# One band product for two batches, moved beside layer 1, and a new order of VectorE's work

## What was changed

The band product takes the row sums of two batches at once (two columns). It goes into layer 1 two batches after the pair's first, behind its second input chunk; for the last pair it goes into layer 3 of batch 7, behind the first chunk. Its output moves from the bank of the transposes to free columns of the low rank's bank, so the transposes no longer wait for a gate, while the low rank of each odd batch now waits for both gates of its pair. ScalarE evaluates two gates one after the other, ahead of the next copy of x2; VectorE opens both in one instruction. VectorE's order changes around that: the row sums of batches 1 and 3 come earlier, h is lowered ahead of the next batch's row sum, and the result of an even batch comes later within its round, behind the lowering of x2T and of half a weight.

```diff
--- before.py
+++ after.py
@@ -85,8 +85,9 @@
         ps_l0 = [[bank[0], bank[1], bank[2], bank[3]], [bank[4], bank[7], bank[5], bank[0]]]
         ps_low = bank[6]
         ps_l1, ps_l3 = [bank[1], bank[2]], [bank[3], bank[7]]
-
-        ps_x2T, ps_conv = bank[4], bank[4]
+        ps_x2T = bank[4]
+
+        ps_conv = bank[6][:, S:S + B]
 
         x_first_loaded, x_rest_loaded = sems("x_first_loaded", 2), sems("x_rest_loaded", 2)
         x_pair_loaded, w0_first_loaded = sems("x_pair_loaded", 2), sem("w0_first_loaded")
@@ -376,7 +377,7 @@
                 nc.scalar.copy(x2T_hi[:, b % 2, :], ps_x2T[:, :]).then_inc(x2T_hi_ready, 1)
 
             def gate_rows(b):
-                act.wait_ge(conv_done, b + 1)
+                act.wait_ge(conv_done, b // 2 + 1)
                 if b == 0:
                     act.wait_ge(inv_length_ready, 1)
                 nc.scalar.activation(gate[:, b:b + 1], ps_conv[:, b:b + 1], ACT.Sigmoid, scale=inv_length[:, b:b + 1]).then_inc(gate_ready, 1)
@@ -422,11 +423,13 @@
                 raise_x2T(b)
                 if 0 < b and b + 2 < B:
                     raise_w1(b + 2, 1)
+                if b % 2 == 1:
+                    gate_rows(b - 1)
+                    gate_rows(b)
                 if b + 1 < B:
                     copy_x2(b + 1)
                 if b == 0:
                     raise_x1T(1, 2)
-                gate_rows(b)
                 raise_h3(b)
                 if b == 0:
                     raise_x1T(1, 3)
@@ -510,9 +513,10 @@
                 nc.vector.scalar_tensor_tensor(out=masked[:, :], in0=position[:, :], scalar=length[:, b:b + 1], in1=x2[b % 2],
                                                op0=ALU.is_lt, op1=ALU.mult, accum_out=row_sum[:, b:b + 1]).then_inc(row_sum_ready, 1)
 
-            def open_gate(b):
-                dve.wait_ge(gate_ready, b + 1)
-                nc.vector.tensor_scalar(gate_plus_1[:, b:b + 1], gate[:, b:b + 1], 1.0, None, ALU.add).then_inc(gate_plus_ready, 1)
+            def open_gates(b):
+
+                dve.wait_ge(gate_ready, b + 2)
+                nc.vector.tensor_scalar(gate_plus_1[:, b:b + 2], gate[:, b:b + 2], 1.0, None, ALU.add).then_inc(gate_plus_ready, 2)
 
             def result(b, cols):
                 dve.wait_ge(gate_plus_ready, b + 1)
@@ -584,38 +588,36 @@
             lower_w3(3)
             lower_w1(2, 0)
             lower_h3(0)
-            open_gate(0)
             lower_w1(2, 1)
+            sum_x2(1)
             lower_x1T(1, 1)
-            sum_x2(1)
             lower_x2T(1)
+            lower_w1(3, 0)
+            open_gates(0)
             result(0, slice(0, D))
-            lower_w1(3, 0)
             lower_h3(1)
-            open_gate(1)
             lower_w1(3, 1)
             sum_x2(2)
             lower_x1T(1, 2)
             lower_x2T(2)
             lower_w1(4, 0)
             lower_h3(2)
+            sum_x2(3)
             lower_x1T(1, 3)
-            open_gate(2)
             lower_w1(4, 1)
             result(1, slice(0, D))
-            sum_x2(3)
             for b in range(3, B):
-                if b < B - 1:
+                if b % 2 == 0:
                     result(b - 1, slice(0, D))
                 lower_x2T(b)
-                if b == B - 1:
-                    result(b - 1, slice(0, D))
                 if b + 2 < B:
                     lower_w1(b + 2, 0)
+                if b % 2 == 1:
+                    open_gates(b - 1)
+                    result(b - 1, slice(0, D))
+                lower_h3(b)
                 if b + 1 < B:
                     sum_x2(b + 1)
-                lower_h3(b)
-                open_gate(b)
                 if b + 2 < B:
                     lower_w1(b + 2, 1)
             for cols in HALVES:
@@ -725,6 +727,8 @@
                     nc.tensor.matmul(ps, hi[:, c, rows], w1_lo[b % 4][:, c, :], start=False, stop=False)
                     if c == after_first:
                         transpose_x2(b - 1)
+                    if c == 1 and b >= 2 and b % 2 == 0:
+                        convolve(b - 2)
                 for c in range(C):
                     last = nc.tensor.matmul(ps, lo[:, c, rows], w1_hi[b % 4][:, c, :], start=False, stop=(c == C - 1))
                 last.then_inc(l1_done, 1)
@@ -735,17 +739,17 @@
                     pe.wait_ge(x1T_lo_ready, C + 1)
                 else:
                     pe.wait_ge(x2T_lo_ready, b)
-                    pe.wait_ge(gate_ready, b)
                 for c in range(C):
                     last = nc.tensor.transpose(ps_x2T[:, c * P:(c + 1) * P], x2[b % 2][:, c * P:(c + 1) * P], identity)
                 last.then_inc(x2T_done, 1)
 
             def convolve(b):
-                pe.wait_ge(row_sum_ready, b + 1)
+
+                pe.wait_ge(row_sum_ready, b + 2)
                 if b == 0:
                     pe.wait_ge(band_step, TAPS)
-                pe.wait_ge(x2T_lo_ready, b + 1)
-                nc.tensor.matmul(ps_conv[:, b:b + 1], band[:, :], row_sum[:, b:b + 1], start=True, stop=True).then_inc(conv_done, 1)
+                pe.wait_ge(h3_lo_ready, b + 1)
+                nc.tensor.matmul(ps_conv[:, b:b + 2], band[:, :], row_sum[:, b:b + 2], start=True, stop=True).then_inc(conv_done, 1)
 
             def layer3(b, between):
                 ps, hi, lo = ps_l3[b % 2][:, :], x2T_hi[:, b % 2, :], x2T_lo[:, b % 2, :]
@@ -759,8 +763,9 @@
                         pe.wait_ge(w3_lo_ready, c + 1)
                     nc.tensor.matmul(ps, hi[:, tokens(c)], w3_hi[:, c, :], start=(c == 0), stop=False)
                     nc.tensor.matmul(ps, hi[:, tokens(c)], w3_lo[:, c, :], start=False, stop=False)
+                    if c == 0 and b == B - 1:
+                        convolve(B - 2)
                     if c == 1:
-                        convolve(b)
                         low_rank3(b, hi, lo)
                 between()
                 for c in range(C):
@@ -772,6 +777,8 @@
             def low_rank3(b, hi, lo):
                 pe.wait_ge(a3_lo_ready, b + 1)
                 pe.wait_ge(x2T_lo_ready, b + 1)
+                if b % 2 == 1:
+                    pe.wait_ge(gate_ready, b + 1)
                 if b == 0:
                     pe.wait_ge(h0_lo_ready, 2)
                 else:
```

## What the kernel has to compute

```python
x = x + x @ W0.T + bias0 + (x @ A0[id0].T) @ B0[id0].T       # layer 0, rank 16
x = x + x @ W1[id1].T                                        # layer 1, a weight per batch
# layer 2: a gate per token
mask = (arange(512) < length[:, None])
y    = (x * mask[:, None, :]).sum(-1) / length[:, None]      # row sum over features
gate = sigmoid(conv1d(y, conv_w, 5 taps, padding 2))         # along the 128 tokens
x = x + x * gate[:, :, None]
x = x + x @ W3.T + bias3 + scale[id3] * (x @ A3[id3].T) @ B3[id3].T   # layer 3, rank 16
```

## Where the time went without the edit

| what | us |
|---|---|
| median of 3 runs (lowest, highest) | 98.24 (98.17, 99.07) |
| the profiled execution's own time | 98.18 |
| its span | 96.4 |
| TensorE busy | 90.0 (93%) |
| VectorE, ScalarE, GpSimd busy | 71.1, 54.5, 53.5 |
| store of batch 1 issued, then load of batch 6's weight (start) | 61.64, 62.75 |
| ScalarE idle ahead of raising that weight's first half at 67.89, released by GpSimd | 2.34 |
| last x1T_lo on VectorE (start, duration); layer 1 of batch 4 on TensorE (start) | 59.01, 0.75; 60.34 |

### Its profile

The page is one execution under the profiler, slowest core; times in us unless marked ns, Lnnn a source line. Parts: engine busy times, 40 slices in busy tenths (PEclk is TensorE's granted clock), DMA queues, the critical chain, the costliest instruction groups (busy, mean ns, idle before and its releaser), DMA issues. The chain is left out here.

```text
span 96.4 us, 1712 instructions
## 1 busy us (share of the span) xinstructions
PE 90.0 (93%) x529; PEld 75.6 (78%) x529; DVE 71.1 (74%) x122; ACT 54.5 (57%) x100; POOL 53.5 (56%) x66
## 2 busy tenths in 40 slices
PE   5995999999999999899999999999998999999950
PEld 4794978888888888688888888888886888888820
DVE  0434969996999939999996966999389998534430
ACT  6112769805999974948667458541786643244200
POOL 2021491070288989328999963702699999705000
PEclk9999999999999999999999999999999999999996
DMA  1969999999960698993007830079998042200203
GB/s 43 232 184 402 389 399 401 260 388 399 391 228 10 156 336 225 417 401 132 7 19 211 314 130 0 24 202 308 383 333 319 0 138 94 109 7 0 109 0 109
DMA packets 8942, 19.78 MB, mean 205 GB/s; under 512 B 998, under 2 KB 2534, under 8 KB 8934
## 3 DMA queue, kind: packets, MB, share of 16 engines
q1 hardware_dynamic: 8688, 19.54, 57.9%
q0 software_dynamic: 96, 0.01, 1.0%
q10 hardware_dynamic: 150, 0.13, 0.4%
HBM read 17.58 MB, written 2.10 MB: 204 GB/s over the span
## 5 line engine op out<-in xcount | busy, mean ns | idle before, releaser
L443 DVE TENSOR_TENSOR w_lo<-w_raw,w_hi 128x1024 fp32r<-128x1024 f32 (+2 forms) x17 | 18.1, 1076 | 1.3 <-ACT w_hi L313 0.7
L443 DVE TENSOR_TENSOR x_lo<-x_raw,x_hi 128x1024 fp32r<-128x1024 f32 (+2 forms) x18 | 16.1, 916 | 0.9 <-ACT x_hi L302 0.6
L255 POOL TENSOR_TENSOR b_cat<-ab_raw,b_cat 32x512 fp32r<-32x512 f32 x8 | 13.1, 1641 | 4.8 <-ACT b_cat L340 4.8
L261 POOL TENSOR_TENSOR w_raw<-w_raw,identity_halo 128x256 f32<-128x256 f32 x8 | 8.9, 1127 | 8.1 <-DMA w_raw<-w1T_dram 8.0
L261 POOL TENSOR_TENSOR x_raw<-x_raw,identity_halo 128x256 f32<-128x256 f32 x8 | 7.1, 895 | 11.2 <-DMA x_raw<-w1T_dram 11.2
L234 POOL TENSOR_TENSOR w_raw<-w_raw,identity_halo 128x128 f32<-128x128 f32 x8 | 8.1, 1020 | 9.0 <-DMA w_raw<-w0T_dram 8.4
L760 PE MATMUL bank<-w_hi,x2T_hi 128*128 128x512 f32 x32 | 13.0, 405 | 0.0
L761 PE MATMUL bank<-w_lo,x2T_hi 128*128 128x512 f32 x32 | 12.6, 394 | 0.0
L327 ACT CAST x_hi<-x_raw 128x1024 fp32r<-128x1024 f32 x8 | 8.2, 1055 | 2.3 <-POOL x_raw L261 2.3
L376 ACT CAST x2T_hi<-bank 128x512 fp32r<-128x512 f32 x8 | 4.7, 586 | 7.5 <-PE bank L740 7.5
L327 ACT CAST w_hi<-w_raw 128x1024 fp32r<-128x1024 f32 x8 | 8.3, 1050 | 0.9 <-POOL w_raw L261 0.9
(11 more groups left out here) (111 smaller groups left out, 227.0 us busy)
## 6 DMA issues: line engine op xcount, KB each, us to landing
w_raw<-w1T_dram SPq DMA_DIRECT2D x8, 512.0 KB, 8.3
x_raw<-w1T_dram SPq DMA_DIRECT2D x8, 512.0 KB, 4.9
ab_raw<-ab_dram SPq DMA_DIRECT2D x8, 288.5 KB, 5.4
out_dram<-w_raw SPq DMA_DIRECT2D x7, 256.0 KB, 2.0
w_raw<-ab_dram SPq DMA_DIRECT2D x6, 288.0 KB, 7.4
x_raw<-xT_dram SPq DMA_DIRECT2D x2, 512.0 KB, 8.0
w_raw<-w3T_dram SPq DMA_DIRECT2D x4, 256.0 KB, 8.5
x_raw<-xT_dram SPq DMA_DIRECT2D x2, 384.0 KB, 5.7
```

Source lines behind the costliest of these rows:

```text
L255: nc.gpsimd.tensor_tensor(b_lo, ab3_raw[0:G, b % 2, B_COLS], b_lo.bitcast(F32), ALU.subtract).then_inc(b3_lo_ready, 1)
L261: nc.gpsimd.tensor_tensor(d, d, identity.unsqueeze(1).broadcast_to([P, 2, P]), ALU.add).then_inc(w1_plus_i, 1)
L443: return nc.vector.tensor_tensor(out_, full, hi.bitcast(F32), ALU.subtract)
```

## Measured

Change in run time: +0.79%.

| | before | after |
|---|---|---|
| median of 11 runs (us) | 98.24 | 99.23 |
| ratio to before | | 1.0079 (95%: 1.0042 to 1.0117) |
| the profiled execution's own time; its span | 98.18; 96.4 | 99.02; 97.2 |

The changed kernel is slower by about 0.8%. The median lies 0.2 us above the range that was forecast.

What follows compares the result with a forecast made beforehand. TensorE was taken to bound the kernel. Minus 0.3 and minus 0.26, plus 0.5 and plus 0.3 us, with some overlap, came to near zero: 98.4 us, range 97.7 to 99.0.

Steps and rivals of the forecast that it cites:

- Two things come back: Losses set against the savings: about 0.5 us at layer 3 of batch 4, 0.3 us at batch 7's low rank.
- h lowered ahead of the row sum: Ahead of the product at 74.34, TensorE's 0.26 us wait for h_cat goes, as VectorE lowers h before the row sum.
- The shorter stream: In TensorE's stream eight band products become four, three among 512-column products at 0.2 us each; about 0.3 us goes.
- Layer 1 of batch 4: It waits some 0.2 us for the last x1T_lo behind batch 3's row sum, having had 0.58 us of slack.
- The chain from the store to the next load: Batch 1's later store delays batch 6's weight load by about 0.5 us; layer 3 of batch 4 loses about 0.5 us.
- The end: The low rank of batch 7 has to wait for two gates, estimated at 0.3 us.

## Afterwards

### Why the prediction was wrong

The forecast was 98.4 us, close to no change: its terms add up to 0.24 us more, of which it kept 0.16 for overlap. Measured were 99.23, ratio 1.0079. The terms it named mostly came out; the loss that decided wasn't among them.

**The main cause of the slowdown is a new wait of TensorE in layer 1 of batch 7, 0.65 us out of 1.13 that the stages lost from layer 3 of batch 0 on.** TensorE waits there for the low part of the second half of the last weight. In VectorE's new order for the round of batch 5 that instruction starts at 81.11 instead of 80.31 us and so falls behind an instruction of GpSimd that starts at 80.49; it then takes 2.30 us instead of 1.28. Before, the weight was ready 1.33 us ahead of need; the later start takes 0.80 of that and the length 1.02. Two kernels show both halves of this. With only the row sum of batch 6 moved behind the weight, the weight took 1.23 us and that layer 1 took 3.21 us instead of 3.84. With VectorE's order untouched and only GpSimd's instruction cut to 32 of its 512 columns, the weight took 1.27 us and the layer 3.21 us too. A kernel with that one round in the order of before also had 3.21 us, and 22.40 us to the end from layer 3 of batch 4 on, where the changed kernel had 23.09 and the kernel before 22.35; in its trace GpSimd's instruction happened to come too late to meet the weight. The Trainium skill, "SBUF — State Buffer", section "SBUF: two separate sides", says that a VectorE instruction with two inputs in SBUF and a GpSimd instruction that reads SBUF contend for a shared pair of ports, an exclusive lock that the one that starts first keeps for its whole instruction. The traces agree: the instruction that started second ended 1.1 us after the end of the first each time, before the change (GpSimd's, 82.72 after 81.59) and with the row sum moved (GpSimd's, 84.31 after 83.18). After the change three took turns: the row sum (two inputs in SBUF as well) from 80.43, GpSimd from 80.49 to 82.32, and the weight from 81.11 to 83.41, which is 1.1 us after GpSimd's end.

**The step that failed: "Two things come back".** The forecast let only two losses come back: the later store and load behind batch 3's earlier row sum, and a wait for two gates at the end. It followed VectorE's order through the round of batch 3 and the tail, but not through the round of batch 5, where the new order puts the half weight behind GpSimd's instruction; the 0.65 us lost there was put at nothing. It counted "h lowered ahead of the row sum" only as a gain of 0.26 us at the product that starts at 74.34 before. That product does wait less (0.16 instead of 0.42 us by start distances), but the row sum that steps aside for h then stands ahead of the next half weight. The row sum isn't late by itself; before, it cost VectorE nothing, because it filled the time in which h wasn't there yet. The same order costs 0.1 us in layer 1 of batch 6 too: its third chunk starts at 76.06, right behind the end of its half weight's low part (76.00), 0.25 us after the band product starts instead of 0.14.

**The shorter stream: right in kind, undersized.** Forecast was a net 0.3 us less. A band product taken out of layer 3 gives 0.18 us where the forecast had 0.14 (the layer goes from 3.70 to 3.52) and one put into layer 1 costs 0.25 (3.20 to 3.45): 8 x 0.18 less 4 x 0.25 makes 0.44.

**Layer 1 of batch 4: right.** Forecast 0.2 us of waiting for its x1T_lo behind the earlier row sum, measured 0.28. That this is absorbed later isn't shown: with that x1T_lo put ahead of the row sum again the wait vanished, and the wait ahead of layer 3 of batch 4 was 0.77 us, but the latter came to 1.07 us in a trace that kept the new order there.

**The chain from the store to the next load: right as a mechanism, half its size in the profiled execution.** The forecast was that the result of batch 1 ends later, the store and the load of batch 6's weight move by 0.5 us, and layer 3 of batch 4 loses 0.5 us. The store moved by 0.16 (61.64 to 61.80), the transposed x2 by 0.25 (69.67 to 69.92), and TensorE, which had done with the stretch ahead 0.17 earlier than before (70.28 instead of 70.45), waited 0.27. VectorE's row sum took 0.75 us in its new place instead of 1.11, and h, behind which it stands, was lowered 0.57 us earlier (58.12 instead of 58.69), so the result came only 0.15 later. ScalarE's last wait ahead of that transposed x2 is for another load behind the same store, that of batch 4's low-rank weights (0.20 us before, 0.18 after); the forecast named only batch 6's weight.

**The end: right.** Forecast 0.3 us of waiting for two gates, measured 0.29. With the low rank of batch 7 put behind the third chunk it was gone, and layer 3 of batch 7 took 3.94 us instead of 4.25, though that kernel's time showed no gain.

Without the wait in layer 1 of batch 7 the ledger would be 1.13 - 0.65 = 0.48 us; I estimate 98.7 us from that, inside the range. What stays open is the exact share of the time: the runs of the experiments scatter by more than the 0.6 us in question, the changed kernel wasn't timed on their chips, and the kernels without that wait stood at 1.0033, 1.0032 and 1.0065 of before, each with an interval that holds 1. The loss ahead of layer 3 of batch 4 also varies: from layer 3 of batch 0 to there the kernel before took 27.63 us, the changed one 28.02, and the six experiments 28.0 to 28.9. With that weight ahead of the row sum, the low rank of batch 7 later and the last x1T_lo ahead of batch 3's row sum, all three at once, the ratio was 0.9944 (0.9872 to 1.0016).

### What to carry to other kernels

When an engine's order changes for every round of a loop, follow it through each round, with what the other engines do at that time, and not only through the one where the change was seen to help. Slack alone doesn't tell which round will lose: batch 7's half weight had 1.33 us before and became late by 0.5, where batch 6's had 0.50 and became late by 0.1. And an instruction that moves out of a hole, a stretch in which its engine would wait anyway, costs its whole length. Where VectorE and GpSimd both read SBUF, ask which one starts first, since 0.8 us of delay in the start became 1.8 us in the end here. And look behind each store for the loads that wait in its queue: with batch 4's result put behind the half weight, 4.5 us later, the load behind its store came late enough for TensorE to wait 1.12 us.

### What the runs showed of the hardware that wasn't expected

An instruction of VectorE over 128x2 numbers (opening two gates) takes 0.15 to 0.17 us alone and took 1.24 to 1.25 us beside a GpSimd instruction in three of the seven traces with the new code. This is the timeline of the kernel whose low rank was moved, GpSimd and then VectorE:

```profile
77.11 2.26 POOL L256 TENSOR_TENSOR b_cat<-ab_raw,b_cat 32x512 fp32r<-32x512 f32 x1
```

```profile
78.15 1.25 DVE L519 TENSOR_SCALAR gate_plus<-gate 128x2 f32<-128x2 f32 x1
```

The instruction is small, but it waited like the long ones. The instructions of VectorE with one input in PSUM (the result at 0.74 to 0.75 us, x2T_lo at 0.67 to 0.69) kept their length beside GpSimd in all rows read.

The time from the issue of a load to what hangs on it varies: the transposed x2 of batch 4 was raised 7.0 us after the issue of batch 6's weight (62.90 to 69.92) in the changed kernel, and 7.9 us after it (62.98 to 70.83) in the kernel with the shortened GpSimd instruction, whose code is the same up to there. What came later in the second is the load of batch 4's low-rank weights, for which ScalarE waited 0.99 us instead of 0.18. The difference of 0.9 us is larger than the 0.65 us that the changed kernel lost in layer 1 of batch 7.
